# A fused transformer layer: units through three banks instead of two, scores head by head, output biases added on TensorE

### What is the reference?

```python
q, k, v = x @ q_w.T + q_b, x @ k_w.T + k_b, x @ v_w.T + v_b   # split into heads
q, k = apply_rope(q), apply_rope(k)
probs = softmax(einsum('bhqd,bhkd->bhqk', q, k) * scaling)
x = layernorm(x + (probs @ v) @ out_w.T + out_b)
p = sigmoid(x @ gate_w.T); p = p / p.sum(-1)
w, idx = top_k(p, 2); w = w / w.sum(-1)
y = sum over the two experts of w * (silu(x @ gate) * (x @ up)) @ down
out = layernorm(x + y)
```

### What does the change do?

Scores are filled and exponentiated one head at a time, in three banks; the fourth bank of the former score set becomes a third bank for units. The units are spread over all sixteen half steps, one after each head's products, and each has its bank given explicitly. The orders of ScalarE, VectorE and GpSimd within an iteration are rewritten to follow TensorE's order. The copy that doubles the maxima moves from ScalarE to VectorE. The output's biases, of features and of logits, are added by one more product (a row of ones by the bias row) in each output unit; x (now in two buffers) and its logits lie in one tile of 272 columns, so that GpSimd's two additions go and VectorE's two additions for each unit become one. The moment scaling on GpSimd comes one iteration later.

```diff
-    (0, "vv1", 3), (0, "pv3", 4),
-    (1, "mt1", 3), (1, "tr0", 4),
-    (2, "tr1", 4), (2, "qk0", 0),
-    (3, "at", 4),
-    (4, "pv0", 3), (4, "op0", 4),
-    (5, "op1", 4), (5, "mt0", 2),
-    (6, "pv1", 3), (6, "ps", 5), (6, "qk1", 0),
-    (7, "vv0", 2), (7, "pv2", 3),
+    (0, 0, "vv0", 3, 0), (0, 1, "vv1", 3, 1),
+    (1, 0, "mt1", 3, 2), (1, 1, "pv3", 4, 0),
+    (2, 0, "qk0", 0, 1), (2, 1, "tr0", 4, 2),
+    (3, 0, "tr1", 4, 0), (3, 1, "pv0", 3, 2),
+    (4, 0, "at", 4, 1), (4, 1, "qk1", 0, 0),
+    (5, 0, "mt0", 2, 2), (5, 1, "pv1", 3, 1),
+    (6, 0, "op0", 4, 2), (6, 1, "op1", 4, 0),
+    (7, 0, "ps", 5, 1), (7, 1, "pv2", 3, 2),
...
-BANK = {name: n % 2 for n, name in enumerate(NAMES)}
+BANK = {u[2]: u[4] for u in UNITS}
...
+        UNIT_BANKS = (6, 7, 3)
...
+        def score_bank(b, head):
+            return banks[(H * b + head) % 3]
...
-            def residual(b):
...
-                pool.tensor_tensor(xb[:], xn[:], bo_sb[:].unsqueeze(1).to_broadcast([P, ST, D]),
-                                   ALU.add).then_inc(s_xb, 1)
...
-                pool.tensor_tensor(xb_gate[:], x_gate[:, b % 3], bo_gate[:].unsqueeze(1).to_broadcast([P, ST, E]),
-                                   ALU.add).then_inc(s_xgb, 1)
...
-                nc.scalar.activation(probs[:, slot], ps_score[:, pair % 2], ACT.Exp, scale=SCALE).then_inc(s_exp, 1)
+                nc.scalar.activation(probs[:, pair % 4, 2 * (head % 2):2 * (head % 2) + 2],
+                                     score_bank(b, head).rearrange("p (k t) -> p k t", k=ST), ACT.Exp, scale=SCALE
+                                     ).then_inc(s_exp, 1)
...
+            def maxima_twice(b, g):
+                dve.wait_ge(s_red, 16 * b + 8 * g + 8)
+                if b >= 1:
+                    dve.wait_ge(filled[f"mt{g}"], b)
+                V_.tensor_copy(max_twice[:, :, g].rearrange("p t (l h) -> p t l h", l=2),
+                               negmax[:, :, g].unsqueeze(2).to_broadcast([P, ST, 2, 8])).then_inc(s_twice, 1)
...
-                V_.tensor_tensor(y[:, t], unit(name)[:, 0:D], xb[:, t], ALU.add).then_inc(emptied[name], 1)
-                V_.tensor_tensor(y_gate[:, t], unit(name)[:, D:D + E], xb_gate[:, t], ALU.add).then_inc(emptied[name], 1)
+                V_.tensor_tensor(y[:, t], unit(name)[:, 0:D + E], xn[:, b % 2, t], ALU.add).then_inc(emptied[name], 1)
...
+                if H * b + head >= 3:
+                    pe.wait_ge(s_exp, H * b + head - 2)
+                for kt in range(ST):
+                    mm = T.matmul(score_bank(b, head)[:, kt * S:(kt + 1) * S],
+                                  stacks[0:SROWS, b % 3, 1, head, kt * P:(kt + 1) * P],
+                                  stacks[0:SROWS, b % 3, 0, head, :], start=True, stop=True)
...
+                        T.matmul(unit(name)[:, 0:D + E], attnT[:, k, t * P:(t + 1) * P], wo[:, k, :],
+                                 start=(k == 0), stop=False)
+                    mm = T.matmul(unit(name)[:, 0:D + E], ones_row[:], bo_sb[0:1, :], start=False, stop=True)
...
+                    for half in range(2):
+                        if runs(i, 3):
+                            scores(i - 3, 2 * step + half)
+                        if runs(i, 2):
+                            max_scores(i - 2, 2 * step + half)
+                        for s, h, name, lag, _ in UNITS:
+                            if (s, h) == (step, half) and runs(i, lag):
+                                fill(i, name)
```

More of the change, by code:

```diff
@@ L52 @@
 UNITS = [
-    (0, "vv1", 3), (0, "pv3", 4),
-    (1, "mt1", 3), (1, "tr0", 4),
-    (2, "tr1", 4), (2, "qk0", 0),
-    (3, "at", 4),
-    (4, "pv0", 3), (4, "op0", 4),
-    (5, "op1", 4), (5, "mt0", 2),
-    (6, "pv1", 3), (6, "ps", 5), (6, "qk1", 0),
-    (7, "vv0", 2), (7, "pv2", 3),
-]
-NAMES = [u[1] for u in UNITS]
-LAG = {u[1]: u[2] for u in UNITS}
-BANK = {name: n % 2 for n, name in enumerate(NAMES)}
-TAKEN_IN = {name: 2 if name[:2] in ("vv", "op") else 1 for name in NAMES}
[8 rows of a table added]
+]
+NAMES = [u[2] for u in UNITS]
+LAG = {u[2]: u[3] for u in UNITS}
+BANK = {u[2]: u[4] for u in UNITS}
+TAKEN_IN = {name: 2 if name[:2] == "vv" else 1 for name in NAMES}
 MAXLAG = 6
@@ L142, in build @@
         wo_turned = attn[:]
[L143 removed]
+        y = sb("y", [P, ST, D + E])
         stats = sb("stats", [P, ST, 6])
@@ L218, in build @@
         s_xT = [sem(f"xT_loaded{u}") for u in range(4)]
-        s_xn = sem("xn_loaded")
+        s_xn = [sem(f"xn_loaded{u}") for u in range(2)]
         s_stack = [sem(f"stack_loaded{u}") for u in range(3)]
@@ L259, in unit @@
         def unit(name, dt=F32):
-            bank = ps_unit[:, BANK[name], :]
+            bank = banks[UNIT_BANKS[BANK[name]]]
             return bank if dt == F32 else bank.bitcast(dt)
@@ L343, in _ @@
                 if runs(i, 3):
-                    if i >= 4:
-                        sp.wait_ge(s_xb, i - 3)
-                    sp.dma_start(xn[:], x_t[:, (i - 3) * ST:(i - 2) * ST, :]).then_inc(s_xn, 16)
+                    if i >= 5:
+                        was_emptied(sp, i - 5, "op0")
+                        was_emptied(sp, i - 5, "op1")
+                    sp.dma_start(xn[:, (i - 3) % 2, :, 0:D], x_t[:, (i - 3) * ST:(i - 2) * ST, :]).then_inc(s_xn[(i - 3) % 2], 16)
                 if runs(i, 1):
@@ L476, in _ @@
             for i in range(ITERATIONS):
-                if runs(i, 1):
-                    split(i - 1, 0)
+                if runs(i, 5):
+                    scale_and_shift(i - 5)
+                if runs(i, 1) and i - 1 not in BY_DVE:
+                    split(i - 1, 1)
                 if i == 2:
@@ L482, in _ @@
                     pool.tensor_copy(running16[:, 0], c("first")).then_inc(s_running, 1)
[L483 to L486, removed]
                 if runs(i, 6):
                     place_rows(i - 6, 0)
+                if runs(i, 0):
+                    turn(i, 0)
                 if runs(i, 6):
                     place_rows(i - 6, 1)
-                if runs(i, 0):
-                    turn(i, 0)
                 if runs(i, 5):
                     running_sums(i - 5)
-                if runs(i, 4):
-                    scale_and_shift(i - 4)
+                if runs(i, 0):
+                    split(i, 0)
                 if runs(i, 0) and i not in BY_DVE:
@@ L522, in empty, with exp @@
                 nc.scalar.copy(dst, src).then_inc(emptied[name], 1)
[L524 to L527, removed]
+            def exp(b, head):
+                pair = head // 2
+                act.wait_ge(s_score, H * b + head + 1)
+                if head % 2 == 0 and pair >= 4:
                     act.wait_ge(filled[f"pv{(pair - 4) // 2}"], b + 1)
-                elif b >= 1:
+                elif head % 2 == 0 and b >= 1:
                     act.wait_ge(filled[f"pv{(pair + 4) // 2}"], b)
-                nc.scalar.activation(probs[:, slot], ps_score[:, pair % 2], ACT.Exp, scale=SCALE).then_inc(s_exp, 1)
+                nc.scalar.activation(probs[:, pair % 4, 2 * (head % 2):2 * (head % 2) + 2],
+                                     score_bank(b, head).rearrange("p (k t) -> p k t", k=ST), ACT.Exp, scale=SCALE
+                                     ).then_inc(s_exp, 1)
             def exchange(b, j):
@@ L548, in high_plane @@
                 nc.scalar.copy(planes[:, b % 2, two, 0], rope_a[:, two]).then_inc(s_high[j], 1)
[L550 to L553, removed]
             def maxima_high(b, g):
@@ L569, in v_out @@
                 empty(b, name, V[:, b % 2, t, :, 0:DH], unit(name)[:, 0:D].rearrange("p (h d) -> p h d", h=H))
-                if b >= 3:
-                    act.wait_ge(s_xgb, b - 2)
-                empty(b, name, x_gate[:, b % 3, t], unit(name)[:, D:D + E])
+                if b >= 2:
+                    was_emptied(act, b - 2, f"op{t}")
+                empty(b, name, xn[:, b % 2, t, D:D + E], unit(name)[:, D:D + E])
             def pv_out(b, g):
@@ L602, in _ @@
             for i in range(ITERATIONS):
-                for step in range(8):
-                    if step == 4 and runs(i, 3):
-                        pv_out(i - 3, 0)
-                    elif step == 6:
-                        if runs(i, 2):
-                            maxima_rows(i - 2, 0)
-                        if runs(i, 3):
[L610 to L623, removed]
+                for head in range(H):
+                    if head == 0 and runs(i, 4):
+                        pv_out(i - 4, 2)
+                    elif head == 4 and runs(i, 4):
+                        pv_out(i - 4, 3)
+                    elif head == 8 and runs(i, 3):
+                        pv_out(i - 3, 0)
+                    elif head == 12 and runs(i, 3):
+                        pv_out(i - 3, 1)
+                    if runs(i, 3):
+                        exp(i - 3, head)
+                    if head == 0:
+                        if runs(i, 3):
+                            v_out(i - 3, 0)
+                    elif head == 1:
```

(141 more changed lines are left out.)

75 lines of the change are left out of this document (19 added, 56 removed).

### Where does the old version spend its time?

The page is one execution under the profiler, slowest core; times in us unless marked ns, Lnnn a source line. Parts: engine busy times, 40 slices in busy tenths (PEclk is TensorE's granted clock), DMA queues, the critical chain, the costliest instruction groups (busy, mean ns, idle before and its releaser), DMA issues.

```text
span 627.9 us, 13545 instructions
## 1 busy us (share of the span) xinstructions
PE 534.3 (85%) x3803; PEld 394.3 (63%) x3803; DVE 386.1 (61%) x1155; ACT 335.9 (53%) x769; POOL 379.8 (60%) x471
## 2 busy tenths in 40 slices
PE   7688889889889889889898898843699999999792
PEld 6555656656656566566566555522588888887582
DVE  3667468677677677676686687443255555555362
ACT  2106566657657657657657666740355555542053
POOL 7516637668768768768768771464155555656153
PEclk9679999999999999999999999996799999999797
DMA  9623344454454354354343354116355555553983
GB/s 297 190 74 91 92 125 115 120 171 129 135 141 129 101 143 118 106 148 118 88 135 102 83 151 158 52 44 179 107 162 162 166 161 164 164 162 107 337 333 134
DMA packets 97864, 89.42 MB, mean 142 GB/s; under 512 B 8608, under 2 KB 88224, under 8 KB 97408
## 3 DMA queue, kind: packets, MB, share of 16 engines
q1 hardware_dynamic: 88464, 67.62, 36.9%
q0 software_dynamic: 6864, 18.82, 10.1%
q10 hardware_dynamic: 2464, 2.11, 1.3%
HBM read 40.08 MB, written 27.10 MB: 107 GB/s over the span
## 4 chain that ended last, share of the span: by engine, by line
PE 62%; DVE 15%; issue 7%; SPq 4%; DMA 4%; ACT 3%; POOL 3%; ACTq 2%; POOLq 0%; DVEq 0%
PE ps_score L1171 11%; PE ps_unit L1034 8%; PE ps_unit L1055 7%; DVE negmax L731 6%; PE ps_max L1019 5%; PE ps_unit L1185 5%; PE ps_score L1007 5%; PE ps_unit L1072 4%; DVE rope_a L739 3%; PE ps_score L1163 3%; PE ps_unit L1039 3%; SPq L308 2%; PE ps_score L1198 2%; DVE mT L749 2%; PE ps_max L1179 1%
## 5 line engine op out<-in xcount | busy, mean ns | idle before, releaser
L731 DVE TENSOR_REDUCE negmax<-ps_max 128x2 f32<-128x512 f32 x256 | 172.3, 683 | 87.2 <-PE ps_max L1019 85.5
L531 ACT ACTIVATE probs<-ps_score 128x1024 f32<-128x1024 f32 x128 | 130.2, 1021 | 23.9 <-PE ps_score L1007 21.0
L505 POOL DMA_INDIRECT ys_dram<-planes,answer_i x79 | 75.7, 959 | 71.3 <-issue 47.1
L1019 PE MATMUL ps_max<-stacks 96*128 96x256 bf16 x512 | 99.0, 275 | 10.0 <-DVE negmax L731 8.9
L430 POOL TENSOR_TENSOR rope_b<-rope_b,cst 128x512 f32<-128x512 f32 x30 | 38.3, 1278 | 77.6 <-ACT rope_b L540 77.4
L1055 PE MATMUL ps_unit<-probs,V 128*32 128x256 f32 x1024 | 68.5, 385 | 18.1 <-ACT rope_b L540 16.9
L1171 PE MATMUL ps_score<-wgu,V 128*128 x316 | 82.2, 383 | 0.0
L1007 PE MATMUL ps_score<-stacks 98*128 98x256 bf16 x512 | 77.3, 273 | 1.5 <-DMA stacks<-mT 1.5
L422 POOL DMA_INDIRECT xs_dram<-x,slot_i x64 | 63.3, 989 | 18.4 <-issue 17.2
L1019 PEld LDWEIGHTS ps_max<-stacks 96*128 96x128 bf16 x512 | 44.3, 98 | 44.0 <-DVE negmax L731 19.7
L1034 PE MATMUL ps_unit<-xT_b,wqk 128*128 128x256 f32 x240 | 61.0, 399 | 4.8 <-ACT rope_b L540 1.8
(11 more groups left out here) (167 smaller groups left out, 973.9 us busy)
## 6 DMA issues: line engine op xcount, KB each, us to landing
stacks<-planes SPq DMA_DIRECT2D x372, 64.0 KB
probs<-xs_dram SPq DMA_DIRECT2D x79, 129.0 KB, 2.2
xT_b<-in_xT SPq DMA_DIRECT2D x16, 256.0 KB, 2.9
wgu<-in_gup SPq DMA_DIRECT2D x8, 512.0 KB, 5.3
xn<-in_x SPq DMA_DIRECT2D x16, 256.0 KB
stacks<-ys_dram SPq DMA_DIRECT2D x3, 1024.0 KB, 11.3
wgu<-ys_dram SPq DMA_DIRECT2D x3, 1024.0 KB, 13.1
out<-x SPq DMA_DIRECT2D x6, 512.0 KB, 3.2
```

The lines of the kernel that those rows point to most:

```text
L505: pool.indirect_dma_start(out=ys_dram, out_offset=bass.IndirectOffsetOnAxis(ap=answer_i[:, u4:u4 + 1], axis=0), in_=yb[:, u4, :], in_offse ...
L531: nc.scalar.activation(probs[:, slot], ps_score[:, pair % 2], ACT.Exp, scale=SCALE).then_inc(s_exp, 1)
L731: V_.tensor_reduce(negmax[:, :, h // 8, h % 8], ps_max[:, h % 2], X, ALU.max, negate=True).then_inc(s_red, 1)
L1019: mm = T.matmul(ps_max[:, head % 2, qt, :], stacks[0:QROWS, b % 3, 0, head, qt * P:(qt + 1) * P], stacks[0:QROWS, b % 3, 1, head, :], star ...
```

### How long did it take before?

| what | before |
|---|---|
| time, median of 3 runs | 629.72 us (626.84 to 630.32) |
| the profiled execution's own time | 629.67 us |
| span of the profiled execution | 627.9 us |
| PE busy | 534.3 us (85%) |
| DVE busy | 386.1 us (61%) |
| POOL busy | 379.8 us (60%) |
| ACT busy | 335.9 us (53%) |
| mean granted TensorE clock, share of full speed | 0.958 |

### What was predicted before the run?

TensorE was taken to set the steady loop's pace: 1.84 us of bank waits removed less 0.66 us added leaves 1.2 us an iteration. Over about 15.5 iterations that is 19 us, giving 611 us, between 599 and 624.

### Did it help?

Faster: a run takes 0.78% less time than it did.

The changed kernel takes 623.65 us (median of 8 runs, 622.28 to 626.26) against 628.89 us for the kernel before (8 runs): a ratio of 0.9922, with a 95% interval of 0.9900 to 0.9944. It is faster by 0.6 to 1.0%, about 5 us; 18 us were forecast.

What follows compares the result with a forecast made beforehand.

Steps and rivals of the forecast that it cites:

- 18 us were forecast: Whole kernel: about 15.5 of the 22 iterations gain 1.2 us each, 19 us, giving 611 us.
- the third bank frees TensorE: Steady loop: third unit bank and spread units end TensorE's waits for emptied unit banks, 20.1 us or 1.84 us an iteration.
- named waits: TensorE, 260 us of steady loop: 14.3 us before probability products, 5.8 before transposes, 5.2 before maxima; 2.3 us an iteration.
- feared stalls at the maxima's two banks: VectorE's stricter order delays reductions, stalls return, 0.66 us an iteration is added, about 640 us; chance of slower 0.08.
- the products for the biases cost 0.46 us an iteration: TensorE's chain of waits: two more products of 272 columns an iteration, 0.23 us each, 0.46 us against the gain.
- switching 0.2 us: Steady iteration: an allowance of 0.2 us for switching more often between heads and units.
- the 1.2 us forecast: Steady iteration: net gain, 1.84 us of removed waits less 0.66 us of added cost.
- waits for the maxima: TensorE waiting for VectorE's reductions, 5.2 us over 260 us, expected to stay; if removed too, about 603 us.
- ScalarE, GpSimd and VectorE have room: Off the path: ScalarE gains 1.4 us on 15.4, GpSimd loses 1.5 us, VectorE trades two small additions for two copies.
- set-up, the draining iterations and the experts stay: Outside the full iterations: time before, in the last iterations and in the experts was taken as unchanged.
- five and a half iterations beside the ten steady ones: Loop: about 15.5 of the 22 iterations were counted as full enough to gain 1.2 us each.

### Why was the prediction right about the steady loop and wrong about the time?

**The main cause of the outcome.** The third unit bank and the new order removed TensorE's waits in the steady loop, as forecast; the start and the end of the loop, which the forecast left alone, took most of the gain back. In the profiled executions the ten steady iterations 5 to 14 became 14.1 us shorter (23.80 to 22.39 us each), the start (up to the first projection of iteration 5) became 7.75 us longer, and the end (from that of iteration 15 to the slots, the last step of the routing) 2.96 us longer, which leaves 3.5 us; in the medians 5.2 us were gained (628.89 to 623.65). With two edits at the start alone (a load of x moved behind the transfers of the planes, and ScalarE's old order in the first two iterations) the kernel took 614.13 us, a ratio of 0.9795 to the kernel before instead of 0.9922.

Inside the iteration the largest cost that the change added is the product that adds the biases. With that product left out, and the x load moved so that transfers could not take over, the iteration was 20.87 us instead of 22.38 us, and the kernel took 591.83 us instead of 618.70 us.

**That the third bank frees TensorE: right.** The prediction put 1.84 us an iteration on waits for emptied banks and expected the third bank to end them. All named waits went, those for the maxima too, and with the units put back into two banks in the new order the iteration was 23.50 us and the kernel took 634.60 us, slower than before. In that kernel the waits for emptied banks were back and those for the maxima were not, so the new order ended the latter. The feared stalls at the maxima's two banks did not come.

**That the products for the biases cost 0.46 us an iteration, and switching 0.2 us: the mis-sized term.** The measured price is 1.51 us. The step that failed was to take one recorded instruction, 0.23 us in the chain of waits, for one product. In these traces a float32 product is two instructions, and this one, of a single row, also has an edge on both sides. In the timeline of TensorE after, the weight load of that product and that of the next score each sit idle for 0.36 us first (in brackets):

```profile
254.21 0.29 PEld L1071 LDWEIGHTS ps_score<-bo_sb,ones_row 1*128 1x128 f32 x2 [0.36 <-issue]
254.21 0.72 PE L1071 MATMUL ps_score<-bo_sb,ones_row 1*128 1x272 f32 x2
...
254.86 0.11 PEld L1004 LDWEIGHTS ps_score<-stacks 98*128 98x128 bf16 x2 [0.36 <-issue]
```

In the kernel without the product the scores' weight loads behind the output projection show no such idle time. In the chain of waits after, one such product takes 0.65 us beside 1.18 us for the whole output projection:

```profile
230.63 1.18 PE ps_score L1069 x4
231.82 0.65 PE ps_score L1071 x2
```

That the iteration still gained 1.41 us, more than the 1.2 us forecast, is partly luck: the other side of the sum was too small as well. Ten iterations before, after, and after without the product and with the x load moved, show TensorE's busy time second behind the length:

```profile
99.90:337.88 237.98, 213.01 (x1782) 147.91 (x1781) 170.20 (x451) 154.31 (x321) 175.99 (x217) 1.00 0.46 125
107.65:331.53 223.88, 222.55 (x1822) 152.91 (x1821) 174.82 (x450) 156.94 (x381) 161.94 (x197) 1.00 0.49 134
95.81:304.47 208.66, 207.33 (x1782) 148.76 (x1781) 179.24 (x450) 157.09 (x381) 161.60 (x197) 1.00 0.52 143
```

TensorE's idle time fell from 2.50 to 0.13 us an iteration. That is 2.36 us where the prediction took 1.84, because the waits for the maxima, 0.5 us that it left standing, went too. A further 0.57 us an iteration went from the busy time of the same 1782 instructions (213.01 against 207.33), which the prediction did not foresee and no run explains. Less the product's 1.51 us, that gives the 1.41 but for rounding.

**That ScalarE, GpSimd and VectorE have room: right.** The exponential of one head takes 597 ns where 596 ns were expected, and none of these engines appears among the waits of TensorE.

**That "set-up, the draining iterations and the experts stay": the step that failed most.** The prediction took their change as nothing, and let five and a half iterations beside the ten steady ones gain 1.2 us each. The experts stayed. The start did not, in two places: of its 7.75 us, 5.22 stand at the first projection of iteration 2 and 2.53 come between there and iteration 5.

First, SyncE issues 24 plane transfers in each iteration (they carry the rotated queries and keys, split into bf16 planes, to the tile that the scores and maxima read), and ahead of them the load of the next x, which waits for the second V projection of the same iteration. In the new order that projection comes one half step later, behind the first V projection and another head. TensorE's maxima need the last transfer. The timeline of SyncE after shows the gap between two iterations of the start (the first line is the last 7 of 12 transfers), and that of TensorE shows what it waits for:

```profile
69.89 4.81 SPq L310 DMA_DIRECT2D stacks<-planes  x7
81.49 0.37 SPq L339 DMA_DIRECT2D xT_b<-in_xT  x1
81.97 8.36 SPq L310 DMA_DIRECT2D stacks<-planes  x12
```

```profile
76.38 0.61 PE L1016 MATMUL ps_max<-stacks 96*128 96x256 bf16 x2 [4.05 <-DMA stacks<-planes]
76.78 2.02 PE L1036 MATMUL ps_unit<-wv,xT_b 128*128 128x272 f32 x4
```

TensorE had stood still for 4.05 us, and after that the granted clock was 0.50, the lower level of 1.2 GHz, from 76.4 to 81.2 us, and each V projection took 2.02 us where 1.08 us is usual; so the load came later still. The same gate stood in the kernel before, but from 30 to 110 us TensorE waited 0.8 us for planes there and 5.3 us after. With the x load put behind the transfers those waits were gone, the first projection of iteration 5 came 8.6 us earlier and the kernel took 618.70 us instead of 623.65. That is more than the 2.53 us lost at this place, so part of it is a gain that the kernel before could have had too.

Second, ScalarE now copies the queries' high plane (the first of their bf16 planes) before it exchanges the keys' halves for the rotation. That copy waits for GpSimd. In iterations 0 and 1 VectorE then gets the keys late, and a set-up step of VectorE behind them in its order (L819), for which TensorE waits, is late too:

```profile
27.08 0.62 ACT L536 CAST planes<-rope_a 128x512 bf16<-128x512 f32 x1 [2.77 <-POOL rope_a L437]
27.60 0.83 ACT L528 ACTIVATE rope_b<-ps_score,bqk_sb 128x256 f32<-128x256 f32 x2
28.47 1.00 DVE L696 TENSOR_TENSOR rope_b<-rope_b,cst 128x512 f32<-128x512 f32 x1 [6.64 <-ACT rope_b L528]
30.71 1.89 PE L1103 MATMUL ps_score<-wv,attn 128*128 128x16 f32 x8 [11.84 <-DVE wv L819]
```

In the kernel before, TensorE waited less than half as long for the same step:

```profile
24.34 1.89 PE L1104 MATMUL ps_score<-wv,attn 128*128 128x16 f32 x8 [5.63 <-DVE wv L830]
```

The first projection of iteration 2 came at 40.17 us instead of 34.95 us, and with the old order on ScalarE at 33.58 us. Up to 2 us of this 5.22 us is chance: in executions without the product, which changes nothing before that point, it came at 38.20 and 38.50 us. The worth of this place in time is not settled: with the old order alone the kernel took 619.92 us, and its interval overlaps that of the kernel after. With both places changed the kernel took 614.13 us against 626.54 us before, clear of that interval.

**The end.** The step that computes slots now lies 16.47 us behind the first projection of its iteration instead of 12.17 us (iteration 15), which costs 4.3 us once; the two iterations after it gain 4.7 us; the last three lose 3.35 us. A large part of this is again the bias product: with it left out, the stretch from the first projection of iteration 15 to the last slots was 8.66 us shorter (85.17 against 93.83 us, the x load moved in both), more than the 2.96 us lost. Part of its price is paid in a thin stretch: TensorE was busy 4.83 of the 8 us from 400 to 408 us at a clock of 1.00, from 408.5 to 414.4 us the granted clock was 0.57 on average, near the lower level, and the last output projections with their biases ran for 5.8 us:

```profile
408.53 1.33 PE L1069 MATMUL ps_score<-wo,attnT 128*128 128x272 f32 x4 [0.77 <-ACT attnT L508]
409.79 1.27 PE L1071 MATMUL ps_score<-bo_sb,ones_row 1*128 1x272 f32 x2
410.99 2.18 PE L1069 MATMUL ps_unit<-wo,attnT 128*128 128x272 f32 x4
413.10 1.27 PE L1071 MATMUL ps_unit<-bo_sb,ones_row 1*128 1x272 f32 x2
```

Before, the two output projections took 2.07 us at a granted clock of 1.00:

```profile
416.01 2.07 PE L1072 MATMUL ps_unit<-wo,attnT 128*128 128x272 f32 x8 [0.77 <-ACT attnT L522]
```

Why the clock fell here was not tested, nor what the new order alone did to the end.

**Why leaving out the product alone gave only 10 us.** Without the product and with nothing else changed the kernel took 613.20 us. In the changed kernel the loop of transfers is as long as TensorE's work. From the timeline of SyncE after: the load of x starts at 239.56 us, the last plane transfer has been issued at 256.87 us, the maxima that need it start at 259.25 us, and the next load of x starts at 261.94 us.

```profile
239.56 0.37 SPq L339 DMA_DIRECT2D xT_b<-in_xT  x1
240.04 8.32 SPq L310 DMA_DIRECT2D stacks<-planes  x12
248.46 0.41 SPq L349 DMA_DIRECT2D xn<-in_x  x1
248.91 7.96 SPq L310 DMA_DIRECT2D stacks<-planes  x12
256.92 0.61 SPq L363 DMA_DIRECT2D xs_dram<-in_pads  x1
261.94 0.38 SPq L339 DMA_DIRECT2D xT_b<-in_xT  x1
```

That is 22.38 us, of which TensorE's work could shrink only in the last 2.7 us, and the product does not lie there. So without the product alone the iteration fell to 21.95 us, with 0.9 us of new waits for the planes in each, and the time to 613.20 us; with the load moved too, to 20.87 us and 591.83 us. The prediction looked at the busy times of the compute engines and never at this queue.

### What carries over to other kernels?

Before crediting a saving to every iteration, follow each queue's loop through the first full iterations: what its first transfer waits for, how long it issues, who needs the last one. A reordering moves those gates even where no transfer is touched, and a removed wait is worth only the distance to the next loop.

A product that adds one row is not small. Count its recorded instructions and its edges, and price it against the small additions that it replaces on engines with idle time; here 1.51 us of the busiest engine replaced 1.5 us of GpSimd's, which was not on the path. No run put those additions back on GpSimd beside the three banks, so what that would give is not shown.

### What did the runs show of the hardware that was not expected?

A one-row float32 product of 272 columns took 0.65 us in the chain of waits, with 0.36 us of idle weight loading at either edge, more than half of the 1.18 us of the full two-product projection beside it.

SyncE took about 0.66 us to issue one plane transfer of 64 KB (7.96 us for 12), so issuing alone fills 16 of the 22.4 us. The Trainium skill ("DMA: Bandwidth & Descriptors", section "Rules for kernel authors") says that spreading transfers over several issuing engines saves only the issue time; here the issue time is the longest part of the loop. No run here spread them in the steady loop.
